# Four-bit feed-forward of a decoder: two quads per loop step, or five quads in flight

## The diff under test

The pass is rewritten; the arithmetic is the same up to how the rounding constant is made. A new helper, wide_segments, runs each engine through segments in which five consecutive quads have a role each: p (hidden values clipped and multiplied by scales, turned, multiplied by down, added to x), c (hidden values scaled and rounded), h (silu times up, maxima), l (input scaled, rounded, turned), m (statistics, normalising, maxima). Four segments fill the pipeline, twelve are full (six loop bodies of two), four drain it.

In detail: (1) normalising moves from DVE to ACT (Identity with a scale and a shift; POOL computes the shift). (2) The product with the inverse scales moves from DVE to POOL, for input and hidden values. (3) ACT computes |a| times 1.0625 * 2^22 (Abs with a scale) into PSUM; the constant is then the maximum of that and 1.0625 * 2^22, taken inside the add and inside the subtract, so that two DVE instructions replace four. (4) The clip moves to POOL, on bf16 values in place, and so does the input's last product. (5) The short chain over the group scales runs once per quad, for the hidden values of h (128 groups) and the input of m (32 groups) side by side, with its scratch in PSUM, eight links instead of nine, and one instruction more to scale the inverses. (6) PSUM: gate, up and turned tiles have one bank each, where they had two (turned input one); the free banks hold the constants. (7) The number of counted semaphores grows from 18 to 43.

The core of the diff:

```diff
+def wide_segments(engine, n_quads, segment, ahead=3):
+    roles = range(-1, ahead + 1)
+    def fixed(t):
+        segment(*[Quad(1 + UNIT * (t + d), (t + d) % 2) if 0 <= t + d < n_quads else None for d in roles])
+    for t in range(-ahead, 1):
+        fixed(t)
+    n_loops = (n_quads - 1 - ahead) // 2
+    with engine.Fori(1, 2 + (n_loops - 1) * 2 * UNIT, 2 * UNIT) as i:
+        for t in (1, 2):
+            segment(*[Quad(i + UNIT * (t + d), (t + d) % 2) for d in roles])
+    for t in range(1 + 2 * n_loops, n_quads + 1):
+        fixed(t)
...
 # ACT
+            def input_grid(q):
+                act.activation(xabs, xa[:], ACT.Abs, scale=GRID).then_inc(sem["xabs"], UNIT)
+            def hidden_grid(q, k):
+                act.wait_ge(sem[f"ha{k}"], q.at + UNIT)
+                act.wait_ge(sem[f"hqn{1 - k}"], q.at + UNIT * k)
+                act.activation(habs, ha[:, k, :], ACT.Abs, scale=GRID).then_inc(sem["habs"], UNIT // 2)
+            def segment(p, c, h, l, m):     # order; each item only if its quad exists
+                hidden_copy(p, 0); gate_silu(h, 1); input_grid(l); hidden_copy(p, 1); gate_silu(h, 2)
+                normalise(m, 0); gate_silu(h, 3); normalise(m, 1); hidden_grid(c, 1)
+                hidden_copy(p, 2); hidden_copy(p, 3); input_copy(l); gate_silu(l, 0); hidden_grid(h, 0)
...
 # POOL
+            def scale_hidden(q, k):
+                pool.tensor_tensor(groups(ha[:, k, :]), groups(half(h, k)), bc(inv[:, k * NH // 2:(k + 1) * NH // 2], 2, G),
+                                   ALU.mult).then_inc(sem[f"ha{k}"], UNIT)
+            def clip_hidden(q, k):
+                pool.tensor_scalar(hqn[:, k, :], hqn[:, k, :], FP4_MAX, -FP4_MAX, ALU.min, ALU.max).then_inc(sem["hclip"], UNIT // 2)
+            def segment(p, c, h, l, m):
+                quantised_hidden(p, 0); scale_hidden(c, 0); scale_input(l); roots(m); scale_hidden(c, 1)
+                clip_hidden(p, 1); clip_input(l); quantised_hidden(p, 1); clip_hidden(c, 0); quantised_input(l)
...
 # DVE
+            def hidden_sum(q, k):
+                dve.scalar_tensor_tensor(out=ha[:, k, :], in0=habs, scalar=GRID, in1=ha[:, k, :], op0=ALU.max,
+                                         op1=ALU.add).then_inc(sem["hsum"], UNIT // 2)
+            def hidden_round(q, k):
+                dve.scalar_tensor_tensor(out=hqn[:, k, :], in0=habs, scalar=GRID, in1=ha[:, k, :], op0=ALU.max,
+                                         op1=ALU.subtract).then_inc(sem[f"hqn{k}"], UNIT)
+            def segment(p, c, h, l, m):
+                hidden_round(p, 1); statistics(m); hidden(h, 0); hidden_sum(c, 0); hidden(h, 1); input_sum(l)
+                hidden_round(c, 0); input_round(l); hidden(h, 2); hidden_maxima(h, 0); hidden(h, 3)
+                input_maxima(m); hidden_maxima(h, 1); hidden_sum(c, 1); block_scales(h, m); residual(p)
```

More of the change, by code:

```diff
@@ L1537, in l0_ffn @@
-        xq = core.sb("f0_xq", [P, PER_ITER * C], BF16)
-        xqT = [core.sb(f"f0_xqT{s}", [P, QUAD * P], BF16) for s in range(STREAMS)]
+        sem = sems(core, "f0", "stats mean ve rstd shift xn xmax x_inv xa xabs xsum xqn xclip xq xqT_ps xqT gate_ps up_ps silu "
+                               "h0 h1 h2 h3 hmax0 hmax1 h_inv ha0 ha1 habs hsum hqn0 hqn1 hclip hq0 hq1 hqT_ps0 hqT_ps1 hqT "
+                               "down_ps0 down_ps1 down_ps2 down_ps3 x_out", "gs")
+        chain = Chain(core, "f0_chain", UNIT)
@@ L1560, in _ @@
         def _(pe):
[L1561 to L1609, removed]
@@ new lines, in turn_input, with gate @@
+            def turn_input(q):
+                pe.wait_ge(sem["xq"], q.at + UNIT)
+                for b in range(QUAD):
+                    ins = pe.transpose(turned(0)[:, b * P:(b + 1) * P], xq[:, b * C:(b + 1) * C], core.ident16[:])
+                ins.then_inc(sem["xqT_ps"], UNIT)
+            def gate(q, b):
+                pe.wait_ge(sem["xqT"], q.at + UNIT)
+                pe.matmul(psum[:, GATE_BANK, :], xqT[:, b * P:(b + 1) * P], core.wq16[:, 0:FF], start=True,
+                          stop=True).then_inc(sem["gate_ps"], UB)
@@ L1629, in _ @@
+            wide_segments(act, N_QUADS, segment)
         @block.gpsimd
         def _(pool):
[L1631 to L1642 removed]
@@ new lines, in segment @@
+            def segment(p, c, h, l, m):
+                if p:
+                    quantised_hidden(p, 0)
+                if c:
+                    scale_hidden(c, 0)
+                if l:
+                    scale_input(l)
+                if m:
+                    roots(m)
+                if c:
+                    scale_hidden(c, 1)
+                if p:
+                    clip_hidden(p, 1)
+                if l:
+                    clip_input(l)
+                if p:
+                    quantised_hidden(p, 1)
+                if c:
+                    clip_hidden(c, 0)
+                if l:
+                    quantised_input(l)
@@ L1649, in _ @@
+            wide_segments(pool, N_QUADS, segment)
         @block.vector
         def _(dve):
[L1651 to L1664 removed]
@@ new lines, in residual, with segment @@
+            def residual(q):
+                dve.wait_ge(sem["down_ps3"], q.at + UNIT)
+                x = quad_cols(core, q, 0, QUAD)
+                dve.scalar_tensor_tensor(out=x, in0=psum[:, DOWN_BANK, :], scalar=core.alpha[:, 2:3], in1=x, op0=ALU.mult,
+                                         op1=ALU.add).then_inc(sem["x_out"], UNIT)
+            def segment(p, c, h, l, m):
+                if p:
+                    hidden_round(p, 1)
+                if m:
+                    statistics(m)
+                if h:
+                    hidden(h, 0)
+                if c:
+                    hidden_sum(c, 0)
+                if h:
+                    hidden(h, 1)
+                if l:
+                    input_sum(l)
+                if c:
+                    hidden_round(c, 0)
+                if l:
+                    input_round(l)
+                if h:
+                    hidden(h, 2)
+                    hidden_maxima(h, 0)
+                    hidden(h, 3)
+                if m:
+                    input_maxima(m)
+                if h:
+                    hidden_maxima(h, 1)
+                if c:
+                    hidden_sum(c, 1)
+                if h or m:
+                    block_scales(h, m)
+                if p:
+                    residual(p)
```

327 lines of the change are left out of this document (248 added, 79 removed).

## The computation

```
def fake_quant_nvfp4(x, global_scale):
    xb = x.reshape(sh[:-1] + (sh[-1] // 16, 16))
    amax = jnp.max(jnp.abs(xb), axis=-1, keepdims=True)
    sc = jnp.clip(amax / 6.0 * global_scale, 0.0, 448.0)
    dq = sc.astype(jnp.float8_e4m3fn).astype(jnp.float32) / global_scale
    a = jnp.clip(jnp.abs(xb) / jnp.where(dq == 0.0, 1.0, dq), 0.0, 6.0)
    q = jnp.sign(xb) * _FP4_VALS[jnp.digitize(a, _FP4_MIDS)]   # 0, .5, 1, 1.5, 2, 3, 4, 6
    return (q * dq).reshape(sh)
```

## The kernel as it stood

| | |
|---|---|
| median of three executions | 2763.05 us |
| the profiled execution: its time, its span | 2770.2 us, 2768.5 us |
| busy share of the span: PE, DVE, ACT, POOL | 68%, 70%, 51%, 36% |
| feed-forward pass on DVE: first instruction to end of last | 886.63 to 1448.65 us |
| mean granted TensorE clock, whole program | 0.829 |

### One profiled run, no edit

How to read it: one execution, slowest core, us unless ns; L and a number is a source line. 1 busy time by engine, 2 the same in 40 slices (tenths; PEclk the granted TensorE clock), 3 DMA queues, 4 the chain that set the end, 5 groups by cost and what they waited for, 6 DMA issues and landing times. The chain is left out here.

```text
span 2768.5 us, 50327 instructions
## 1 busy us (share of the span) xinstructions
PE 1884.5 (68%) x16174; PEld 1365.0 (49%) x16174; DVE 1943.8 (70%) x4290; ACT 1414.2 (51%) x2467; POOL 994.6 (36%) x930
## 2 busy tenths in 40 slices
PE   1777776999996122222225655899995889888888
PEld 1555554667675011111113433677773666666666
DVE  4799984888886888888865554788885455555553
ACT  1688884777774111111122222777772566555554
POOL 1465663888885111111111111688882000000000
PEclk7689996999998555555556776999997999999999
DMA  4000000000001100000000000000000000000000
GB/s 119 2 0 0 0 1 20 22 14 21 21 17 61 31 0 0 0 0 0 0 0 0 0 0 10 8 7 9 5 1 1 1 8 8 8 8 8 8 8 8
DMA packets 54148, 29.85 MB, mean 11 GB/s; under 512 B 18776, under 2 KB 50608, under 8 KB 54064
## 3 DMA queue, kind: packets, MB, share of 16 engines
q1 hardware_dynamic: 53920, 28.75, 3.8%
q10 hardware_dynamic: 144, 0.05, 0.0%
HBM read 24.60 MB, written 4.19 MB: 10 GB/s over the span
## 5 line engine op out<-in xcount | busy, mean ns | idle before, releaser
L2803 DVE SCALAR_TENSOR_TENSOR m_z<-psum,bias_col,m_hb 128x304 f32<-128x304 f32 x256 | 134.3, 531 | 208.1 <-ACT m_hb L2659 198.6
L2659 ACT ACTIVATE m_hb<-psum,bias_col 128x304 f32<-128x304 f32 x256 | 130.7, 511 | 171.8 <-PE psum L2558 171.2
L182 POOL TENSOR_SCALAR mln_ve<-mln_mv 128x4 f32<-128x4 f32 x16 | 4.5, 280 | 490.2 <-DVE mln_mv L149 490.2
L2558 PE MATMUL psum<-m_xt,w_fc 128*128 128x304 f32 x512 | 175.5, 424 | 4.5 <-ACT m_xt L2651 4.5
L2561 PE MATMUL psum<-m_xt,w_gate 128*128 128x304 f32 x512 | 174.8, 423 | 0.0
L1390 POOL TENSOR_TENSOR x_gated<-x_score,x_gate 128x1232 f32<-128x1232 f32 x64 | 166.5, 2601 | 22.1 <-ACT x_score L1325 18.7
L2570 PE MATMUL psum<-m_hid,w_proj 128*128 128x304 f32 x512 | 172.2, 423 | 0.0
L1627 ACT COPY f_hqT<-psum 128x512 bf16<-128x512 bf16 x64 | 35.9, 587 | 256.3 <-PE psum L1589 256.3
L1332 ACT COPY x_pT<-psum 77x512 f32<-77x512 f32 x256 | 136.0, 582 | 58.8 <-PE psum L1203 58.4
L1397 POOL TENSOR_TENSOR x_gated<-x_gated,x_rden 128x1232 f32<-128x1232 f32 x64 | 143.9, 2248 | 44.0 <-DVE x_rden L1476 38.9
L1641 POOL TENSOR_TENSOR f_hq<-f_t_a,f_t_sc 128x2048 bf16<-128x2048 f32 x16 | 58.9, 3678 | 273.1 <-DVE f0ln_spare L1680 273.1
(11 more groups left out here) (397 smaller groups left out, 5751.6 us busy)
## 6 DMA issues: line engine op xcount, KB each, us to landing
x_ctx<-in_ctx_dram SPq DMA_DIRECT2D x32, 154.0 KB
x_resident<-in_x_dram SPq DMA_DIRECT2D x8, 512.0 KB, 7.3
out_dram<-x_resident SPq DMA_DIRECT2D x8, 512.0 KB, 3.2
x_mask<-in_mask_BxSxS_ik_dram SPq DMA_DIRECT2D x16, 154.0 KB, 2.9
x_gate<-in_fside_BxSxS_dram SPq DMA_DIRECT2D x16, 154.0 KB, 2.5
w_fc<-in_L_ffn_w_c_fc_dram SPq DMA_DIRECT2D x1, 2048.0 KB, 10.3
w_gate<-in_L_ffn_w_gate_dram SPq DMA_DIRECT2D x1, 2048.0 KB, 15.3
const<-in_const_dram SPq DMA_DIRECT2D x1, 607.0 KB, 3.7
```

Of the source, the lines that this page charges most:

```text
L2558: pe.matmul(psum[:, 2 + k % 2, 0:N * K], core.w_fc[:, e, f * P:(f + 1) * P], rhs, start=True, stop=True).then_inc(sem["h_ps"], PER_STEP)
L2659: act.activation(hb[:, k % 2, :], psum[:, 2 + k % 2, 0:N * K], ACT.Identity, bias=bias[:, fcb + k:fcb + k + 1]).then_inc(sem["h"], PER_STEP)
L2803: dve.scalar_tensor_tensor(out=z[:, k % 2, :], in0=psum[:, 4 + k % 2, 0:N * K], scalar=bias[:, gb + k:gb + k + 1], in1=hb[:, k % 2, :], op ...
```

## On the chip

The changed kernel takes 2511.41 us (median of four executions, 2508.74 to 2513.51); the kernel before, on the same chip, 2763.2. The profiled execution took 2510.06 us (span 2508.3). The mechanism came out as predicted and a size did not: the pass is 37 us shorter than the 344 us of the forecast, 32 of them in the twelve full segments.

A forecast was written before the change was run, and what follows sets the result against it. DVE was taken to bound the pass: twelve full segments 240 us, ends 103.4 and copies 0.5 make 344 against 562.0, 218 less; from the median 2763 that gave 2545 us, own range 2528 to 2560, with rivals 2528 to 2592.

The forecast's parts named there:

- DVE's sum of a full segment: DVE's work for one quad in a full segment: prices together 19.05 us, plus 1.0, gives 20.0 us per quad.
- the 1.0 for joints: Some 25 joints between DVE's instructions and the loop's edge, added to each full segment as an estimate: 1.0 us.
- chain of scales: DVE's seven short links over 160 groups, a reciprocal and two scalings per quad: 3.7 to 4.5 us, taken as 4.3.
- the forecast's own sign: Test for the full segments: the forecast is wrong if the period is off 20 us by more than one.
- The range's own lower end: Whole kernel at 2528 us: scales at 3.7 us and joints at half, 18.9 us per quad, a little at the ends.
- Ends: Four filling segments (8.6, 8.7, 15, 19 us) and draining (17.5, 16, last two quads 18.6): together 103.4 us.
- No wait ends last on DVE: In a full segment no wait for another engine delays DVE, so the segment is DVE's sum.
- the walk: Item-by-item check of one full segment from h_inv's writing, giving each DVE item's slack: 0.9, 0.7, 1.7, 0.6 us.
- The upper end of 19.1: POOL's highest estimated work per quad, 19.1 us against 15.0 taken; below DVE's 20.
- A: Rival: ACT loads function tables in each of six loop bodies, 1.9 us each, 11 us, 2556 us; chance 0.13.
- B: Rival: handoffs, not DVE's sum, set the segment at 22.7 us; +38 us, 2583 us; chance 0.22.
- C: Rival: DVE and POOL shut each other out, so their sums add to 35 us per quad; 2794 us; chance 0.03.

The follow-up runs named there:

- Experiments 1: Changed kernel, with DVE waiting after each of the 16 items of its segment for that item's own end: 2560.05 us, ratio 0.9258.
- experiment 2: Changed kernel with one more DVE reduction of 1024 values per quad, which nobody reads: 2526.5 us, ratio 0.9131.
- Experiment 4: Changed kernel with one extra POOL product of 1024 values between the arrival of the scales and scale_hidden(c, 0): 2534.06 us, ratio 0.9164.
- experiment 5: Changed kernel with a dummy one-column Exp on ACT per loop body before hidden_copy(p, 0), forcing table loads: 2523.16 us, ratio 0.9141.
- 6: Changed kernel with all scratch of the chain over the group scales in SBUF instead of PSUM: 2525.23 us, ratio 0.9141.
- 8: Changed kernel with the four normalisings of a quad back on DVE instead of ACT: 2561.18 us, ratio 0.928.
- 9: Changed kernel with the three clips of bf16 values on DVE instead of POOL: 2524.21 us, ratio 0.9135.
- 10: Changed kernel with the products with the inverse scales on DVE instead of POOL, operands in SBUF: 2546.64 us, ratio 0.9212.
- 11: Changed kernel with the rounding constant cut out on DVE by two instructions and used from SBUF; output not the layer's: 2651.73 us, ratio 0.9604.

## Afterwards

### Why the prediction came out as it did

**The step that failed: DVE's sum of a full segment**, "20.0 us per quad", and in it "For some 25 joints between instructions and the loop's edge I add 1.0". Measured 17.35. Set out by distances between starts in the segment above: four products 4 x 0.66 = 2.6 (forecast 3.0), hidden sums and rounds 4 x 1.13 = 4.5 (5.1), input's 1.2 (1.5), maxima 2.9 (3.1), statistics 1.3 (1.3), residual 0.7 (0.75), scales 4.3 (4.3), together 17.4. The mean over the twelve is 17.35, and the 2.6 us to the forecast came from three errors of one direction:
- the 1.0 for joints is not there outside the chain of scales;
- 14 long instructions count with 0.08 less than their duration, 1.1 us. Experiments 1 and 2 show these two: what DVE pays is the distance, and the overlap goes when each item waits for the one in front;
- durations, 0.4 us: the sum of 1024 values was L1673's form stretched, 1.27; it takes 1.21, and one of 512 takes 0.68 while the product stays at 0.74. The forms differ in the scalar, which L1673 reads from memory (alpha); that this is the reason was not tried by itself. The reduction of 1024, 1.22, was the better row for the length.

Over twelve segments that is 32 us of the 37. By the forecast's own sign, a period off 20 by more than one, it was wrong. The overlap could have been read before: the eight normalisings of the earlier trace rows last 5.60 us together, while their durations, 7 x 334 and 3809 ns, add up to 6.15, so 0.08 of each joint runs double. The range's own lower end, "chain at 3.7 and joints at half", let a joint fall to +0.02 us and never below nothing; this is why it ended at 2528 and not below 2511.

**Ends.** Filling 51.3 forecast (8.6, 8.7, 15, 19), 47.5 measured (8.4, 8.2, 14.0, 16.9): most of the difference is in the last two, where DVE's sum was again too long. Draining 52.1 against 51.1 is near by luck: the two segments were 2.5 us shorter together (16.1 and 14.9 for 17.5 and 16) and the end of the last two quads 1.5 longer (20.1 for 18.6), with waits of 2.4 and 6.8 us for the down product.

**What bounded the pass before** was read rightly (but for slice 13, which is a six and not an eight): DVE's work per quad falls from 28.8 to 16.9 us (39.02/40 of 17.35), its idle time from 6 to 0.4 per full segment.

**The chain of scales**, 4.3: the number was hit (1013.58 to 1017.87), in part by luck. The durations add up to 4.04; the rest are the gaps of 0.03 to 0.13 between dependent links, which the forecast had counted elsewhere, in its 1.0 for joints.

**The order.** "No wait ends last on DVE" held in every full segment, but for a gap of 0.13 us in the first. Two instructions of ACT:

```profile
1002.61 1.03 ACT L1716 ACTIVATE psum<-f_ha 128x1024 f32<-128x1024 f32 x1 [2.67 <-POOL f_ha L1784]
...
1004.05 0.69 ACT L1711 ACTIVATE f_silu<-psum,alpha 128x512 f32<-128x512 f32 x1
```

hidden_grid ended at 1003.64 and the sum started at 1004.17, slack 0.5 (forecast 0.9); the second silu ended at 1004.74 and its product started at 1005.30, 0.6 (0.7). The slacks held in spite of a segment 2.6 us shorter, since POOL and ACT start from the same scales. Experiment 4 shows what they are worth, and that the walk left out one wait, that of hidden(h, 0) for scale_hidden(c, 0), with 1.0 us of slack.

**POOL**: products of 1024 1.93 us (forecast 1.84), bf16 or float alike, of 512 1.06 (0.92), clips 1.04 and 0.61 as taken. About 2.5 us of the segment are left. The upper end of 19.1 was not reached, or POOL would have set the segment.

**Rivals.** A is false: one table load in the pass and none in the loop bodies, where the forecast had weighed two and one; forced, it costs 2.5 us per body against 1.9 (experiment 5). B is false: DVE is busy 97% of the full segments (202.56 of 208.20), and an added reduction costs its full distance (experiment 2). C is false in this kernel, and true as a mechanism wherever its condition is made (6, 8, 9, 10, 11): L1673's form kept 742 ns beside POOL. The Trainium skill (SBUF — State Buffer, Who interferes with whom) gives the condition as two SBUF inputs, or a two-port mode; the cases 10 (two inputs) and 11 agree with it, and so do 6, 8 and 9, if their tensor_scalar from SBUF to SBUF ran in such a mode; no row names the mode, only the rate speaks for it (1024 values in 0.69 us where a tensor_tensor takes 1.22).

### What to carry to other kernels

Price an instruction of a saturated engine by the distance from its start to the next start in a full stretch of the trace, not by its duration: a dependent and an independent neighbour differ by 0.17 us or more. When work is spread over DVE and POOL, look first at where the operands lie: the sums with one operand in PSUM (1.21 us) and the maxima with their one operand in SBUF (1.21) ran side by side with POOL; instructions with two inputs in SBUF, and tensor_scalars from SBUF to SBUF at double rate (1024 values in 0.69), took turns with it. And give the helper engine's products a place in the order with an eye on who waits: the same 1.93 us cost nothing in one place and 18.5 us over the pass in another.

### What the runs showed of the hardware

- Long DVE instructions that don't wait for each other start 0.08 us before the one in front ends. One that waits for it starts 0.03 (short links) or 0.09 us after its end, and up to 0.58 after where it has several waits.
- Consecutive tensor_scalar instructions from SBUF to SBUF are held more than once by POOL's list: four of 0.33 us took 4.27.
- The holding goes both ways: POOL's 0.23 became 1.04 and its 1.06 became 2.04 beside DVE instructions with two SBUF operands.
- A table load of 1.28 us was followed by its user after 0.01 us.
